# A decoder layer on 8 cores: early loads in halves, self-attention scores over 32 rows, maxima subtracted on GpSimd, fills in another order

## The chip, the cores and the metric

The kernel runs on the 8 cores of one Trainium2 chip, two batch rows on each; the cores don't talk to each other. A core has TensorE (PE), VectorE (DVE), ScalarE (ACT), GpSimd (POOL) and SyncE (SP), which issues the loads here. The metric is device time in microseconds of the slowest core. A run of this kernel is one call; the time before is the median of three.

## What is computed

One pre-norm decoder layer: self-attention with a distance penalty, cross-attention to a context of 722 rows, and 16 experts with top-6 gates; 16 batch rows of 100 tokens, width 512, 16 heads of 32.

```
x = x + attn(layernorm(x))            # below
x = x + xattn(layernorm(x), ctx)      # softmax(q k' / sqrt(32)) v, projected
x = x + ffn(layernorm(x))             # router, top 6 of 16, gated sum of x @ expert_w[e]

# attn
logits = einsum('bhqd,bhkd->bhqk', q, k) / sqrt(32)
logits = logits - softplus(decay_alpha)[:, None, None] * abs(i - j)
out = einsum('bhqk,bhkd->bhqd', softmax(logits), v)
out = out.transpose(0, 2, 1, 3).reshape(B, T, D) @ out_w.T + out_b
```

## The kernel before

Every engine has its own program, written out by hand, and the programs meet in counting semaphores. An engine does its instructions strictly in the order written. Weights and context come in float32, are split into a high and a low half-precision part (ScalarE writes the high part; VectorE the low part of weights, GpSimd the low part of the context), and a product of two such pairs is three matmuls (`product`).

Loads all go on SP's queue, one behind another, in the order of `PIECES`: three self-attention weight blocks (`qkv` 0 to 2), the context of batch row 0 in two halves (`ctx0`), the cross-attention's key and value weights (`xqkv` 1, 2), the output weights (`wo`), the query weights (`xqkv` 0), the context of row 1. Small inputs stand between them; the bias rows (`rows`, 606 KB) and the router's weights stand ahead of `ctx0`. There are four raw buffers, so a load from the fifth on waits until the piece four before it is split.

First stage: layer norm of the tokens, turned by TensorE; queries and keys as rows of heads (`qk_out`, `keys_out`), where keys are spread into a cleared array `kbd` that has each head's 32 rows in a block of its own, so that one matmul over 128 rows gives four heads' scores; values (`values`, `v_out`). ScalarE evacuates the last two keys behind its split of `ctx0`.

Second stage, from "F1" on: self-attention, in four parts m (half the heads of one batch row): `scores`, `logits` (adds the penalty and takes the maximum), `exponentials` (one activation for each head, which subtracts the maximum and adds up the row), `invert_sums`, `scale_probs` on GpSimd, `turn_probs`, `attend`, `project_out`. Between them TensorE does fills: products of the cross-attention's keys ("K", u, half; 1.85 us each) and values ("V", b, chunk). `FILL_AT` says which fill stands at which point (F1 to F10 here, then M0 to M4, then the steps, each step named by unit and chunk). Fills use two PSUM banks in turn, so a fill waits for the evacuation (ScalarE high part, VectorE low part, `evacuate`) of the fill two before it. Then come the second layer norm, the cross-attention's queries (the query product), fill point F10, and the load of `QS`, the stacked queries.

Third stage: 48 steps (8 units of 6 chunks) of cross-attention, with fills of the second batch row and expert products dealt into the steps (`DEALT`: first point, parts per unit of work, the work), then the router and the experts.

## Time and profile before

| what | value |
|---|---|
| median of 3 runs | 254.1 us (252.64 to 257.03) |
| the profiled execution's own time | 253.72 us |
| span on its slowest core (core 0) | 251.9 us |
| spans of the 8 cores | 246.2 to 251.9 us |
| busy in the span: PE, DVE, ACT, POOL | 89%, 70%, 60%, 52% |
| DMA, mean over the span | 146 GB/s |

The span runs from the first to the last instruction of a core; the time has 1.8 us around it. Busy shares are means over stages with different limits, so the stage at hand has to be read by itself, by windows, by the chain of waits (which work ended last, step by step) and by each engine's timeline, where the idle time ahead of an instruction and what ended it stand in brackets at the end of a row. Two fifths of the span lie ahead of the steps.

### The profile page before, as it was taken

To read this page: it belongs to the slowest core of one execution; us is meant where nothing else is said; L and a number is where in the kernel's file an instruction comes from. 1 tells how busy PE (TensorE), PEld (TensorE's weight loads), DVE (VectorE), ACT (ScalarE), POOL (GpSimd) and SP (SyncE) were. 2 spreads that over 40 slices of the span, in tenths; PEclk is the share of its full clock that TensorE was granted. 3 is DMA by queue.
4 is the path that set the end of the run, shared out by engine and by line. 5 is a ranking of instruction groups with operands and counts; after the bars stand their busy time and mean duration, and the time that the engine had idled before them with its cause. 6 is when DMAs were issued, how large, how long until landed. Compare 5 with 4: busy or idle time off the path is not lost.

```text
span 251.9 us, 6387 instructions; the slowest of 8 cores (246.2 to 251.9 us)
## 1 busy us (share of the span) xinstructions
PE 223.5 (89%) x2564; PEld 169.4 (67%) x2564; DVE 175.9 (70%) x314; ACT 151.1 (60%) x370; POOL 130.2 (52%) x133
## 2 busy tenths in 40 slices
PE   7576799999999799898998987898899699999994
PEld 3375346564586465675555655787779599999893
DVE  1746699587353467777888786897536894999743
ACT  2746899995472147787977877779524460951000
POOL 5089725621345014655656554567479508309593
PEclk9889999999999999999999997999999999999999
DMA  5999783300996995009927990000396059470001
GB/s 148 272 281 281 298 314 120 117 0 23 130 283 162 125 190 217 0 5 139 275 98 100 172 393 18 0 3 4 50 333 254 1 110 390 164 311 0 3 0 65
DMA packets 11752, 36.83 MB, mean 146 GB/s; under 512 B 5506, under 2 KB 6274, under 8 KB 8778
## 3 DMA queue, kind: packets, MB, share of 16 engines
q1 hardware_dynamic: 11724, 36.44, 52.9%
q8 instruction: 20, 0.33, 0.5%
q14 instruction: 8, 0.07, 0.1%
HBM read 30.96 MB, written 0.42 MB: 125 GB/s over the span
## 4 chain that ended last, share of the span: by engine, by line
PE 35%; DVE 19%; DMA 16%; ACT 14%; POOL 6%; issue 6%; SPq 3%; POOLq 1%; DVEq 0%; ACTq 0%
PE psum L1221 24%; DVE ew_lo L862 8%; DMA raw<-ctx 7%; DMA raw<-expert_w 6%; POOL acc L612 4%; ACT P_hi L828 3%; PE psum L1420 3%; DVE negm L1078 3%; ACT ew_hi L645 3%; ACT P L829 2%; DMA QS<-qx_hi 2%; POOL P_lo L598 2%; PE psum L1477 2%; PE psum L1446 1%; ACT probs L721 1%
## 5 line engine op out<-in xcount | busy, mean ns | idle before, releaser
L598 POOL TENSOR_TENSOR P_lo<-P,P_hi 128x400 f16<-128x400 f32 (+1 forms) x48 | 46.1, 961 | 46.1 <-ACT P L829 46.1
L1221 PE MATMUL psum<-nT_hi,ew_hi 128*128 128x100 f16 (+1 forms) x368 | 66.5, 224 | 1.1 <-DVE tmp L975 0.6
L1221 PE MATMUL psum<-nT_hi,ew_lo 128*128 128x100 f16 (+1 forms) x368 | 66.6, 224 | 0.0
L1221 PE MATMUL psum<-nT_lo,ew_hi 128*128 128x100 f16 (+1 forms) x368 | 66.5, 224 | 0.0
L862 DVE SCALAR_TENSOR_TENSOR ew_lo<-raw,ew_hi 128x512 f16<-128x512 f32 x64 | 49.4, 810 | 7.6 <-ACT ew_hi L645 7.5
L645 ACT ACTIVATE ew_hi<-raw 128x512 f16<-128x512 f32 x64 | 37.5, 628 | 15.5 <-DMA raw<-expert_w 10.6
L612 POOL TENSOR_TENSOR acc<-acc,tmp 128x800 f32<-128x800 f32 (+1 forms) x15 | 24.9, 1663 | 24.0 <-DVE tmp L975 22.1
L1221 PEld LDWEIGHTS psum<-nT_hi,ew_hi 128*128 128x128 f16 x368 | 36.0, 98 | 1.6 <-DVE tmp L975 0.8
L1221 PEld LDWEIGHTS psum<-nT_lo,ew_hi 128*128 128x128 f16 x368 | 36.0, 98 | 0.1
L1221 PEld LDWEIGHTS psum<-nT_hi,ew_lo 128*128 128x128 f16 x368 | 36.0, 98 | 0.0
L1078 DVE TENSOR_REDUCE negm<-psum 100x1 f16<-100x722 f32 x32 | 29.1, 908 | 7.6 <-PE psum L1420 7.1
L828 ACT ACTIVATE P_hi<-psum 128x400 f16<-128x400 f32 (+1 forms) x48 | 24.4, 507 | 14.1 <-PE psum L1477 13.6
L829 ACT ACTIVATE P<-psum 128x400 f32<-128x400 f32 (+1 forms) x48 | 24.3, 507 | 0.0
L1420 PE MATMUL psum<-KS,QS 96*100 96x361 f16 x64 | 15.6, 326 | 8.9 <-DVE negm L1078 7.5
L562 POOL TENSOR_TENSOR ctx_lo<-raw,ctx_hi 128x722 f16<-128x722 f32 x8 | 12.3, 1560 | 19.7 <-ACT ctx_hi L645 19.7
L1221 PE MATMUL psum<-ctx_hi,wx_hi 128*128 128x361 f16 x64 | 20.3, 317 | 0.6 <-DVE wx_lo L862 0.6
L1221 PE MATMUL psum<-ctx_hi,wx_lo 128*128 128x361 f16 x64 | 20.3, 317 | 0.0
L1221 PE MATMUL psum<-ctx_lo,wx_hi 128*128 128x361 f16 x64 | 20.2, 316 | 0.0
L1446 PE MATMUL psum<-VA,P_hi 128*128 128x65 f16 (+1 forms) x192 | 17.5, 193 | 1.1 <-POOL P_lo L598 1.0
L1221 PE MATMUL psum<-wx_hi,ctx_hi 128*128 128x512 f16 (+1 forms) x48 | 18.2, 379 | 0.0
L1221 PE MATMUL psum<-wx_lo,ctx_hi 128*128 128x512 f16 (+1 forms) x48 | 18.2, 379 | 0.0
L1221 PE MATMUL psum<-wx_hi,ctx_lo 128*128 128x512 f16 (+1 forms) x48 | 18.2, 379 | 0.0
(158 smaller groups left out, 506.4 us busy)
## 6 DMA issues: line engine op xcount, KB each, us to landing
raw<-expert_w SPq DMA_DIRECT2D x16, 1024.0 KB, 11.8
raw<-xqkv_w SPq DMA_DIRECT2D x3, 1024.0 KB, 8.8
raw<-ctx SPq DMA_DIRECT2D x4, 722.0 KB, 9.4
KS<-k_hi SPq DMA_DIRECT2D x8, 361.0 KB, 7.7
raw<-qkv_w SPq DMA_DIRECT2D x2, 1024.0 KB, 13.9
KS<-k_lo SPq DMA_DIRECT2D x4, 361.0 KB, 10.2
raw<-qkv_w SPq DMA_DIRECT2D x2, 512.0 KB, 7.4
raw<-out_w SPq DMA_DIRECT2D x1, 1024.0 KB, 5.8
```

Of the source, the lines that this page charges most:

```text
L562: pool.tensor_tensor(lo[:, kd, :], raw_of(piece)[:, kd, :], hi[:, kd, :], ALU.subtract).then_inc(split_lo_pool, 1)
L598: pool.tensor_tensor(P_lo[r][0:m, 0:HB * T], P32[r][0:m, :], P_hi[r][0:m, 0:HB * T], ALU.subtract).then_inc(p_los, 1)
L612: pool.tensor_tensor(a, a, t, ALU.add).then_inc(e_add, 1)
L645: last = act.activation(split_of(piece)[0][:, kd, :], raw_of(piece)[:, kd, :], ACT.Copy, scale=weight_scale(piece))
L828: act.activation(P_hi[r][0:m, 0:HB * T], bank(4 + n % 2, m, HB * T), ACT.Exp, scale=SCALE)
L829: act.activation(P32[r][0:m, :], bank(4 + n % 2, m, HB * T), ACT.Exp, scale=SCALE).then_inc(p_exp, 1)
L862: dve.scalar_tensor_tensor(out=lo[:, kd, :], in0=raw_of(piece)[:, kd, :], scalar=weight_scale(piece), in1=hi[:, kd, :], op0=ALU.mult, op1= ...
L1078: dve.tensor_reduce(negm[:, h:h + 1], psum[0:T, bk:bk + 2, 0:SH], AX.XY, ALU.max, negate=True).then_inc(max_rd, 1)
L1221: mm = pe.matmul(dst, a, b, start=(n == 0), stop=(n == 3 * KD - 1), skip_group_check=parts > 1)
L1420: mm = pe.matmul(bank(max_bank(h) + i, T, SH), QS[0:SROWS, j, f, tokens(b)], KS[u // 2 % 2][0:SROWS, j, u % 2, SH * i:SH * i + SH], start= ...
L1446: pe.matmul(psum[:, 6 + u % 2, o:o + VW], P_hi[r][0:m, q], VA[b][0:m, c, h, :], start=(c == 0 and j == 0), stop=False, skip_group_check=True)
L1477: mm = pe.matmul(psum[0:m, 4 + n % 2, j * T:j * T + T], KS[u // 2 % 2][:, j, u % 2, c * P:c * P + m], QS[:, j, f, tokens(b)], start=True, ...
```

## The change

- **Loads.** The input comes in two loads, one for each batch row. The weight blocks `qkv` 0, 1, 2 and `xqkv` 1 come in two halves each, with a semaphore for the first half, and ScalarE splits half by half. Of the bias rows only the value bias (columns 0 to 511) stays ahead of `ctx0`; the others and the router's weights follow `xqkv` 2.
- **Start.** 15 warm-up matmuls instead of 20, and 3 behind each turning of tokens. The layer norm of the first row goes ahead alone. The query product does its first half of the sum for all four blocks, then the second.
- **Scores.** Keys are evacuated whole (`kT`, one activation each on ScalarE; VectorE's part and the clearing of `kbd` are gone), and scores are 16 matmuls over 32 rows for each batch row, each group of rows into a bank of its own. Both value products stand behind the scores of batch row 0. Heads are kept in another order (`probs`, `pT`, `decay_bias`), and the penalty is 4 GpSimd instructions instead of 16.
- **Softmax.** GpSimd subtracts the maxima (`subtract_max`), one activation makes the exponentials of a part, VectorE adds up the rows.
- **Fills.** Points F1 to F13, one fill to a point at first, keys 0 to 2 ahead of the values. Keys 3 now stand ahead of the query product; keys 4 at the point behind it (F13); keys 5 at M0 to M3, the first value of row 1 at M4, keys 6 and 7 in thirds over the first two units.

```diff
-WARM_UP = 20
+WARM_UP = 15
+WARM_BETWEEN = 3
+HALVED = [("qkv", 0), ("qkv", 1), ("qkv", 2), ("xqkv", 1)]
 DEALT = [
-    ("M0", 2, [("K", 4, 0), ("K", 4, 1)]),
-    ("M4", 1, [("K", 5, 0)]),
-    ((0, 0), 2, [("K", 5, 1), ("V", 1, 0), ("K", 6, 0), ("K", 6, 1), ("K", 7, 0), ("K", 7, 1)]),
+    ("M0", 2, [("K", 5, 0), ("K", 5, 1)]),
+    ("M4", 1, [("V", 1, 0)]),
+    ((0, 0), 3, [("K", 6, 0), ("K", 6, 1), ("K", 7, 0), ("K", 7, 1)]),
...
-        ("F1", [("K", 0, 0), ("K", 0, 1)]), ("F2", [("K", 1, 0)]), ("F3", [("K", 1, 1)]), ("F4", [("V", 0, 0)]),
-        ("F5", [("V", 0, 1)]), ("F6", [("V", 0, 2)]), ("F7", [("V", 0, 3)]), ("F8", [("V", 0, 4), ("K", 2, 0)]),
-        ("F9", [("K", 2, 1)]), ("F10", [("K", 3, 0), ("K", 3, 1), ("V", 0, 5)])):
+        ("F1", [("K", 0, 0)]), ("F2", [("K", 0, 1)]), ("F3", [("K", 1, 0)]), ("F4", [("K", 1, 1)]), ("F5", [("K", 2, 0)]),
+        ("F6", [("K", 2, 1)]), ("F7", [("V", 0, 0)]), ("F8", [("V", 0, 1)]), ("F9", [("V", 0, 2)]), ("F10", [("V", 0, 3)]),
+        ("F11", [("V", 0, 4), ("K", 3, 0)]), ("F12", [("K", 3, 1)]),
+        ("F13", [("V", 0, 5), ("K", 4, 0), ("K", 4, 1)])):
...
-            sp.dma_start(rows[:], row_bias).then_inc(rows_ld, 16)
+            sp.dma_start(vb_row, row_bias[:, 0:D]).then_inc(vb_ld, 16)
+            for piece in range(3, PIECE["xqkv", 2] + 1):
+                load(piece)
+            sp.dma_start(rows[:, D:], row_bias[:, D:]).then_inc(rows_ld, 16)
             sp.dma_start(router_raw[:], router_w).then_inc(router_ld, 16)
...
+            def subtract_max(m):
+                pool.wait_ge(s1_max, m + 1)
+                with_heads(m, sm_max, ALU.add).then_inc(s1_sub, 1)
...
-                for h in range(hf * H // 2, (hf + 1) * H // 2):
-                    pr = probs[b][:, h // HB, (h % HB) * T:(h % HB + 1) * T]
-                    last = act.activation(pr, pr, ACT.Exp, bias=sm_max[b][:, h:h + 1], accum_out=sm_sum[b][:, h:h + 1])
+                act.wait_ge(s1_sub, m + 1)
+                act.activation(pr, pr, ACT.Exp).then_inc(s1_exp, 1)
...
             def invert_sums(m):
                 dve.wait_ge(s1_exp, m + 1)
+                dve.tensor_reduce(sm_sum[b][:, half(hf)], by_head(b)[:, half(hf), :], AX.X, ALU.add).then_inc(s1_sum, 1)
...
+                for f in range(KD):
+                    for j in range(HB):
+                        r = slice(HD * j, HD * j + HD)
+                        mm = pe.matmul(psum[0:T, SCORE_BANK + j, f * T:f * T + T], qT[r, f, tokens(b)],
+                                       kT[r, f, tokens(b)], start=True, stop=True)
...
-            values(0)
             pe.wait_ge(qk_ev, KD)
             pe.wait_ge(k_ev, KD)
-            pe.wait_ge(k_ev2, KD)
             scores(0)
+            values(0)
+            values(1)
+            pe.wait_ge(s1_t, 2)
             scores(1)
-            values(1)
-            scores(2)
-            pe.wait_ge(s1_t, 1)
-            scores(3)
+            fill("F1")
+            fill("F2")
+            fill("F3")
             pe.wait_ge(v_ev, LB)
-            fill("F1")
             turn_probs(0)
-            fill("F2")
+            fill("F4")
             turn_probs(1)
```

What the change moves, on three engines. VectorE between the second pair of logits and the first fills, before (`V_161` is the value row of batch row 1, `wx_lo` the low part of key or value weights, `k_lo` a key fill's evacuation, `RECIPROCAL` the inverse of a part's sums):

```order
L925 SCALAR_TENSOR_TENSOR V_161<-psum,rows 100x512
L862 SCALAR_TENSOR_TENSOR wx_lo<-raw_93,wx_hi 128x512 x4
L948 RECIPROCAL sm_sum_74<-sm_sum_74 100x8
L939 SCALAR_TENSOR_TENSOR probs_156<-psum,decay_bias 100x800
L942 TENSOR_REDUCE sm_max_73<-probs_156 100x8
L939 SCALAR_TENSOR_TENSOR probs_156<-psum,decay_bias 100x800
L942 TENSOR_REDUCE sm_max_73<-probs_156 100x8
L948 RECIPROCAL sm_sum_74<-sm_sum_74 100x8
L991 SCALAR_TENSOR_TENSOR k_lo<-psum,k_hi 128x361 x2
L862 SCALAR_TENSOR_TENSOR wx_lo<-raw_94,wx_hi 128x512 x4
```

and now, at the same place (`sm_max` a part's maxima, `TENSOR_REDUCE sm_sum` the new sums):

```order
L875 SCALAR_TENSOR_TENSOR wx_lo<-raw_93,wx_hi 128x512 x4
L945 TENSOR_REDUCE sm_max_72<-probs_155 100x8 x2
L939 SCALAR_TENSOR_TENSOR probs_156<-psum,decay_bias 100x800 x2
L996 SCALAR_TENSOR_TENSOR k_lo<-psum,k_hi 128x361
L926 SCALAR_TENSOR_TENSOR V_160<-psum,rows 100x512
L996 SCALAR_TENSOR_TENSOR k_lo<-psum,k_hi 128x361
L926 SCALAR_TENSOR_TENSOR V_161<-psum,rows 100x512
L951 TENSOR_REDUCE sm_sum_74<-probs_155 100x8
L953 RECIPROCAL sm_sum_74<-sm_sum_74 100x8
L996 SCALAR_TENSOR_TENSOR k_lo<-psum,k_hi 128x361
```

Both of the first part's reciprocals stood ahead of the first key evacuation; the first now stands behind two of them and both value rows, with a sum ahead of it.

GpSimd between the context and the second batch row's context, before (`sm_sum` rows are `scale_probs`, `X<-X,rows` adds the bias):

```order
L537 TENSOR_SCALAR decay_bias<-neg_dist,softplus 100x100 x16
L562 TENSOR_TENSOR ctx_lo<-raw_95,ctx_hi 128x722 x2
L562 TENSOR_TENSOR ctx_lo<-raw_92,ctx_hi 128x722 x2
L550 TENSOR_TENSOR probs_155<-probs_155,sm_sum_74 100x800 x2
L543 TENSOR_TENSOR X<-X,rows 100x512
```

and now:

```order
L543 TENSOR_TENSOR decay_bias<-neg_dist,softplus 100x400 x4
L574 TENSOR_TENSOR ctx_lo<-raw_95,ctx_hi 128x722 x2
L574 TENSOR_TENSOR ctx_lo<-raw_92,ctx_hi 128x722 x2
L555 TENSOR_TENSOR probs_155<-probs_155,sm_max_72 100x800 x2
L555 TENSOR_TENSOR probs_155<-probs_155,sm_sum_74 100x800 x2
L555 TENSOR_TENSOR probs_156<-probs_156,sm_max_73 100x800 x2
L550 TENSOR_TENSOR X<-X,rows 100x512
```

Two subtractions (`sm_max`) come ahead of each batch row's scalings.

ScalarE around the load of the context, before (`kbd` is half of a key's evacuation, `ctx_hi<-raw_95` the first half of `ctx0`):

```order
L645 ACTIVATE wqkv_hi<-raw_94 128x512 x4
L692 ACTIVATE qT<-psum,qkb_col 128x200 x2
L697 ACTIVATE kbd<-psum,qkb_col 32x2x100 x4
L645 ACTIVATE ctx_hi<-raw_95 128x722 x2
L697 ACTIVATE kbd<-psum,qkb_col 32x2x100 x4
```

and now:

```order
L661 ACTIVATE wqkv_hi<-raw_94 128x512 x2
L711 ACTIVATE qT<-psum,qkb_col 128x200 x2
L661 ACTIVATE wqkv_hi<-raw_94 128x512 x2
L711 ACTIVATE kT<-psum,qkb_col 128x200 x2
L661 ACTIVATE ctx_hi<-raw_95 128x722 x2
L711 ACTIVATE kT<-psum,qkb_col 128x200 x2
```

The last two keys still stand behind the first half of the context, in two instructions instead of four.

## Rows read from the trace of the kernel before

**Rows 1.** Cores: us from the first to the last instruction, mean granted clock
```profile
core 0: 251.9 us, clock 0.986
core 1: 246.2 us, clock 0.990
```

**Rows 2.** Chain of waits, core 0: start us, us, engine, output, line, instructions
```profile
35.37 2.42 DVE wx_lo L862 x4
...
37.92 3.86 PE psum L1221 x24
...
51.40 2.59 PE psum L1221 x12
...
90.33 1.95 PE psum L1221 x12
```

**Rows 3.** Chain of waits, core 1
```profile
7.68 14.44 DMA raw<-ctx
...
34.26 3.86 PE psum L1221 x24
```

**Rows 4.** Load of the bias rows; timeline of ScalarE, core 0 (start, us, ..., [idle before])
```profile
rows<-row_bias SPq DMA_DIRECT2D x1, 606.2 KB
...
15.85 2.19 ACT L645 ACTIVATE wqkv_hi<-raw 128x512 f16<-128x512 f32 x4 [2.67 <-DMA raw<-qkv_w]
...
20.31 2.19 ACT L645 ACTIVATE wqkv_hi<-raw 128x512 f16<-128x512 f32 x4 [1.64 <-DMA raw<-qkv_w]
...
22.40 0.72 ACT L692 ACTIVATE qT<-psum,qkb_col 128x200 f32<-128x200 f32 x2
...
25.79 1.50 ACT L645 ACTIVATE ctx_hi<-raw 128x722 f16<-128x722 f32 x2 [1.06 <-DMA raw<-ctx]
```

**Rows 5.** Windows, core 0: length, busy of PE, PEld, DVE, ACT, POOL; clock, DMA
```profile
37.90:72.80 34.90, 34.60 (x261) 20.68 (x262) 24.38 (x43) 27.36 (x82) 12.35 (x9) 1.00 0.45 88
...
92.10:102.10 10.00, 10.00 (x98) 6.41 (x96) 7.06 (x9) 7.86 (x18) 4.71 (x5) 1.00 0.51 202
...
102.10:113.10 11.00, 9.89 (x123) 7.08 (x121) 8.92 (x16) 8.94 (x22) 6.58 (x7) 1.00 0.01 1
...
113.10:123.60 10.50, 9.56 (x112) 5.94 (x110) 8.21 (x15) 8.61 (x22) 5.98 (x7) 1.00 1.04 156
...
134.10:144.80 10.70, 9.12 (x108) 6.14 (x107) 9.12 (x15) 8.65 (x21) 6.49 (x8) 1.00 1.02 157
```

**Rows 6.** Timelines of ScalarE, VectorE and GpSimd, core 0: a fill's evacuation, softmax steps
```profile
80.79 0.47 ACT L752 ACTIVATE k_hi<-psum 128x361 f16<-128x361 f32 x1 [1.38 <-PE psum L1221]
...
81.30 0.53 DVE L991 SCALAR_TENSOR_TENSOR k_lo<-psum,k_hi 128x361 f16<-128x361 f32 x1 [1.31 <-ACT k_hi L752]
...
34.67 0.69 DVE L925 SCALAR_TENSOR_TENSOR V<-psum,rows 100x512 f32<-100x512 f32 x1
...
38.77 0.99 DVE L942 TENSOR_REDUCE sm_max<-probs 100x8 f32<-100x800 f32 x1
...
41.59 0.19 DVE L948 RECIPROCAL sm_sum<-sm_sum 100x8 f32<-100x8 f32 x1
...
41.87 1.52 POOL L550 TENSOR_TENSOR probs<-probs,sm_sum 100x800 f32<-100x800 f32 x1 [2.38 <-DVE sm_sum L948]
```

**Rows 7.** Timeline of TensorE, core 0: scores and first attention product
```profile
29.14 2.90 PE L1267 MATMUL psum<-kbd,qT 128*100 128x400 f32 x8 [1.46 <-ACT kbd L697]
...
47.12 0.89 PE L1290 MATMUL psum<-pT,V 100*32 100x100 f32 x32 [0.28 <-ACT pT L728]
```

**Rows 8.** Core 4: the same scores; window over them, granted clock behind POOL
```profile
27.42 4.59 PE L1267 MATMUL psum<-kbd,qT 128*100 128x400 f32 x8 [1.92 <-ACT kbd L697]
...
27.80:31.00 3.20, 3.20 (x6) 1.46 (x5) 0.80 (x1) 3.12 (x6) 3.00 (x3) 0.50 0.65 202
```

**Rows 9.** Timelines of VectorE and GpSimd, core 0: both at once
```profile
42.76 4.06 DVE L862 SCALAR_TENSOR_TENSOR wx_lo<-raw,wx_hi 128x512 f16<-128x512 f32 x4
...
43.35 1.72 POOL L543 TENSOR_TENSOR X<-X,rows 100x512 f32<-100x512 f32 x1
```

296 lines of the change are left out of this document (150 added, 146 removed).

## The prediction

> **What bounds the kernel now.** I read the cores first, since the time is that of the slowest: core 0 ends at 251.9 us, core 1 at 246.2 [rows 1]. The chain of waits says why they differ. On core 0 ScalarE starts the first half of the context of batch 0 at 25.79, having waited for its load [rows 4]; on core 1 that load lands at 7.68 + 14.44 = 22.12 [rows 3], 3.7 us earlier. The first fill (a product of the cross-attention's keys) starts at 37.92 on core 0 [rows 2] and at 34.26 on core 1 [rows 3]: the same 3.7 us. So up to the first fill a late load is simply passed on, and most of it reaches the end.
>
> Next the windows. From 37.9 to 72.8, first fill to the query product, TensorE is busy 34.60 of 34.90 us [rows 5]: there it is the bound, and what is added to it there is paid in full. In the first unit of cross-attention it is busy 10.00 of 10.00; in the second 9.89 of 11.0, in the third 9.56 of 10.5, in the fifth 9.12 of 10.7 [rows 5]. So only the first unit is bound by TensorE alone: the fifth has hardly a fill left and is no shorter.
>
> **Part by part.** I follow core 0 and add up against the profiled execution's own time, 253.72 us (span 251.9 and 1.8 around it); the median of the runs is 254.1, so the two agree within 0.4.
>
> *Start: input in two loads, 15 warm-ups and 3 after each turn, queries by halves.* Nothing: the key product needs the second weight block, which ScalarE got only at 15.85 after waiting for its load [rows 4], and the total of bytes ahead of it is unchanged. If that cover were gone it would be worth at most the wait of 2.67 us in that row.
>
> *Loads.* Of the 606.2 KB of bias rows [rows 4] only the first 512 of 1552 columns, 200 KB, still go ahead of the context; 406 KB and the 32 KB of router weights go behind. From 20.31 to 25.79 [rows 4] 606 + 32 + 722 = 1360 KB landed, 248 KB/us, so 438 KB are 1.8 us; at the mean rate since the start (4945 KB by 25.79, 192 KB/us) they are 2.3 us. I take **-2.3** (1.8 to 2.3), since the rows are the slower part.
>
> *From the context to the scores.* Before: 25.79 to 29.14 [rows 4, 7], 3.35 us, namely two splits in 1.50, four 32-row writes of keys, and the first matmul. Now two splits and two full evacuations at 0.72 / 2 = 0.36 each [rows 4]: 1.50 + 0.72 + 0.1 = 2.3. **-1.05.**
>
> *From the scores to the first fill.* Before 37.92 - 29.14 = 8.78. Now TensorE does scores(0), both value products, scores(1), then the fill. A value product has the shape of the 12 matmuls that take 2.59 [rows 2]; two are 5.2. The scores s of one batch are not in the trace in their new form: 16 heads over 32 rows each. Upper bound: they run one behind another; 16 x 100 columns are as many as the 4 x 400 that one batch had before in 2.90 [rows 7]. Lower bound: four at a time, like the attention product, 16 heads on 32 columns each in 0.89 [rows 7]. Adjacent heads lie in different rows of the array and write different banks, so I take 0.95. Then 2 x 0.95 + 5.2 = 7.1: **-1.7** (-1.8 to +2.2). VectorE is ready sooner: 0.95, two passes like the reduce at 0.99 [rows 6] and the low parts at 2.42 [rows 2], 5.4 in all.
> The Trainium skill, "TensorE: Matmul & The Clock Gate", section "Why this matters for your kernels", gives four 32-row tiles side by side as 3.07 times one behind another; by an estimate from it s would be 2.9 / 3.07 = 0.94, and the sum as above. No run here shows it yet.
>
> *TensorE's clock.* The last key product now follows the evacuation of qT 2 and 3, which follows the first half of the third weight block; between 15.85 and 20.31 [rows 4] that half lands near 18.1, plus 1.1 of split, 0.7 of evacuation and two products makes about 21. Scores start at 25.79 - 2.3 + 2.3 = 25.8. The value product that filled this gap is now behind the scores, so TensorE idles 4 to 5 us. On core 4 an idle time of 1.92 us ahead of the scores was enough: the granted clock there was 0.50, 1.2 GHz, from 27.8 to 31.0, and the 8 matmuls took 4.59 instead of 2.90 [rows 8, 7]. I take that price once: **+1.7** (0 to 1.7).
> The Trainium skill, the same page, section "HAM oscillation — how this bites in real kernels", warns of just this: gaps in which the array waits put it back to half clock, gap after gap. By it the price is paid; core 0, idle 1.46 us before the same scores, kept its clock [rows 7].
>
> *The fills up to the query product.* Two more key fills (3 0 and 3 1) stand ahead of it. Two fills take 3.86 including the tail [rows 2], 3.7 without: **+3.7**. Then a wait. TensorE turns the first probabilities behind fill F3. They need their sums, and VectorE now has the sum behind its evacuation of F2 and behind the second value row: from the end of F2, k_hi and k_lo until 81.83 from 80.79 plus 0.2 (1.24 in all), the value row 0.62 (0.69 less its overlap), the sum 0.95 (a reduce of that size takes 0.99), the reciprocal 0.19, GpSimd's scaling 1.52, 0.1 of signals [rows 6]: 4.6. F3 covers 1.85. **+2.8** of idle TensorE (+2.5 to +3.0), whatever the head start is. Before, the first reciprocal stood ahead of every evacuation and nobody waited.
> GpSimd's subtractions, four of 1.52 like the scalings [rows 6], and the exponentials, one per half at about 1.50 / 2 x 800 / 722 = 0.83 [rows 4] instead of eight, lie beside F1 and F2: the exponentials are done about 1.5 us before VectorE comes to the sum. Without that cover it would cost 1.5. What ScalarE saves, about 8 us, is worth no more than the 0.30 that TensorE idled here. Later the same queues meet once more: the low parts of the value weights now stand ahead of the evacuation of F5, which F7 needs; alone they take 2.42 [rows 2], beside GpSimd's bias addition 4.06 [rows 9]. **+0.5** (0 to 1.4). Idle time that was there: **-0.3**.
>
> *Queries to steps.* F13 has as much as F10 had, and the wait for the query stack behind it stays. At M4 a value fill (2.59) replaces the key fill (1.95) ahead of the first step: **+0.7**. In the first two units a third of a key fill per step replaces halves: 2.6 and 1.85 us less for TensorE. The second unit I put at the third's 10.5 instead of 11.0; the first, bound by TensorE, gains up to 10.0 - 7.86 (ScalarE's share [rows 5]), and I take 0.8, as the other units stay above 10 with TensorE less busy. **-1.3** (-0.3 to -4.4).
>
> *Off the path:* 4 decay products instead of 16; the clearing of the padded keys.
>
> **Sum:** -2.3 - 1.05 - 1.7 + 1.7 + 3.7 + 2.8 + 0.5 - 0.3 + 0.7 - 1.3 = +2.75, so 256.5 us. The head start of about 3.4 us is used up by two fills and a stall; less is left for the steps, but those are only partly bound by fills.
>
> **Rivals.**
> 1. *The clock stays up in the gap.* Core 0 speaks for it, the longer gap against it. 256.5 - 1.7 = 254.8.
> 2. *The clock falls twice*, also in the 2.8 us wait at F3, longer than core 4's. 256.5 + 1.7 = 258.2.
> 3. *Scores not side by side* (ends slower). Each head has its own weights of 100 columns to load, and if they queue, s is 2.9 and the first fill comes 3.9 us later: 260.4. It decides from s = 2.3 on, where 2 x 1.35 us brings the sum past 259.2. For it: only a page and another tiling speak for the lower bound.
> 4. *The steps were waiting for fills.* Both units give back 4.4 in place of 1.3, the clock holds and nothing stalls at F5: 256.5 - 3.1 - 1.7 - 0.5 = 251.2. If the stall at F3 vanishes too: 248.4. Against it: the fifth unit, and VectorE's order.
> 5. *The change doesn't bring the context forward* (the bytes behind it were not what it waited for): 256.5 + 2.3 = 258.8. Against it: 5.5 us for 1360 KB.
>
> **How the numbers follow.** Forecast 0.40, rival 1 0.17, rival 2 0.13, rival 3 0.12, rival 4 0.13 (0.08 of it under 249), rival 5 0.05. A measurement of this kernel tells about 2% from no change: 249.0 to 259.2. Slower takes rival 3 and some of rivals 2 and 5 on top of other late terms: 0.19. Faster 0.09, the rest 0.72. The range 251.2 to 260.5 takes in rival 4 without its last step and rival 3, and leaves some 0.15 out.
>
> **What would show it.** In the profile after: context split at 23.5; scores near 25.8 and 0.9 long (x32), 2.7 or more if rival 3 holds; granted clock 0.50 behind them; first fill at 34.5; TensorE idle 2.5 to 3 us ahead of the first turning of probabilities, released by GpSimd; query product 1.5 to 4 us later than 72.8; first unit of steps about 9.2. I am wrong if TensorE doesn't idle at F3, or if the first two units together take under 19 us.

## The result, and the profile after

The changed kernel takes 260.75 us (median; 260.18 to 260.85), the kernel before in the same session 253.37: a ratio of 1.0291, 95% interval 1.0248 to 1.0335. It is slower, by 7.4 us, where 256.5 and no change were forecast. The profiled execution took 260.18 us, 6.5 more than the one of before. In several of the runs below pairs of cores spent some 160 us at a mean clock near 0.8, with kernels of either kind; such cores and executions are left out, and a run without a ratio is read by its stages.

Cores after, three of eight (span, mean granted clock); before: [rows 1].

```profile
core 0: 254.4 us, clock 0.985
...
core 6: 258.2 us, clock 0.966
core 7: 252.6 us, clock 0.980
```

The slowest core is another one, and it has the lowest clock. So it is in all four executions of the changed kernel: the slowest core is 6, 4, 1 and 3, each time the one with the lowest mean clock, 0.966 or 0.967 of 258.2 to 259.0 us, which is 8.5 to 8.8 us lost. I follow core 6 and take core 7 for comparison. TensorE, core 6 (start, us, ..., idle time ahead in brackets); the rows that answer in the kernel before are [rows 2, 7]:

```profile
22.68 1.67 PE L1287 MATMUL psum<-kT,qT 32*100 32x100 f32 x32 [2.54 <-ACT kT L711]
...
31.89 0.96 PE L1287 MATMUL psum<-kT,qT 32*100 32x100 f32 x32
...
41.16 0.86 PE L1299 MATMUL psum<-ident,probs 100*100 100x100 f32 x8 [2.66 <-issue]
...
67.42 0.42 PE L1231 MATMUL psum<-wop_hi,attT_hi 128*100 128x512 f16 x1 [1.08 <-DVE attT_lo L957]
```

The scores start earlier than on any core before, and at full clock they take 0.96 us: the heads lie side by side, four at a time, as assumed, and rival 3 is out. Ahead of the first scores TensorE idles 2.54 us here (0.80 to 2.76 over the eight cores), ahead of the first turning 2.66 (2.40 to 2.67). Windows of core 6 over the times behind these two gaps (length, busy of PE, PEld, DVE, ACT, POOL, granted clock, DMA):

```profile
22.00:24.00 2.00, 1.32 (x32) 1.35 (x32) 0.00 (x0) 1.92 (x4) 2.00 (x2) 0.54 1.01 341
24.00:26.00 2.00, 2.00 (x15) 0.98 (x9) 1.51 (x2) 1.65 (x4) 2.00 (x3) 0.50 0.97 398
26.00:28.00 2.00, 2.00 (x6) 1.04 (x5) 2.00 (x4) 0.77 (x2) 2.00 (x1) 0.50 0.95 279
28.00:30.00 2.00, 2.00 (x8) 1.04 (x7) 2.00 (x4) 1.07 (x3) 2.00 (x1) 0.76 1.05 259
...
42.00:44.00 2.00, 2.00 (x11) 1.14 (x9) 0.00 (x0) 0.61 (x2) 2.00 (x2) 0.66 0.00 0
44.00:46.00 2.00, 2.00 (x12) 1.62 (x10) 0.52 (x2) 0.82 (x2) 0.07 (x1) 0.50 0.00 0
```

One minus the clock, times the length, is the time that a fall takes away: 3.4 us behind the first gap, 1.7 behind the second. Each fall on each core, before and after, takes 1.7 us or twice that, but for those at the end of the span. Core 6 has two more single ones, from 110 and from 158 us, 8.5 in all without the one at its end. Behind the wait for the first turning the clock falls on cores 1 to 6 and stays up on 0 and 7. The length of the wait doesn't tell them apart: it is 2.40 us on cores 0, 1, 2 and 4, and 2.46 on 3 and 7.

VectorE and GpSimd of core 6, two timelines; before, the same splits took 2.42 us, or 4.06 beside GpSimd [rows 2, 9], and a scaling 1.52 [rows 6]:

```profile
38.24 0.97 DVE L951 TENSOR_REDUCE sm_sum<-probs 100x8 f32<-100x800 f32 x1
39.25 0.20 DVE L953 RECIPROCAL sm_sum<-sm_sum 100x8 f32<-100x8 f32 x1
...
46.83 2.49 DVE L875 SCALAR_TENSOR_TENSOR wx_lo<-raw,wx_hi 128x512 f16<-128x512 f32 x4
...
54.05 4.27 DVE L875 SCALAR_TENSOR_TENSOR wop_lo<-raw,wop_hi 128x512 f16<-128x512 f32 x4
...
59.44 1.37 DVE L1059 TENSOR_SCALAR rT_hi<-router_raw 128x64 f16<-128x64 f32 x1
```

```profile
39.53 3.05 POOL L555 TENSOR_TENSOR probs<-probs,sm_sum 100x800 f32<-100x800 f32 x2 [6.38 <-DVE sm_sum L953]
...
46.99 3.71 POOL L555 TENSOR_TENSOR probs<-probs,sm_max 100x800 f32<-100x800 f32 x1 [2.92 <-DVE sm_max L945]
...
54.60 1.97 POOL L555 TENSOR_TENSOR probs<-probs,sm_sum 100x800 f32<-100x800 f32 x1
...
59.21 3.06 POOL L574 TENSOR_TENSOR ctx_lo<-raw,ctx_hi 128x722 f16<-128x722 f32 x2 [2.64 <-ACT ctx_hi L661]
```

The first two rows of VectorE and the first of GpSimd are the stall as forecast: sum at 38.24, reciprocal, scaling from 39.53, and turning at 41.16. The others are a collision: the subtraction at 46.99 ends at 50.70, 1.4 us behind the split beside it (46.83 + 2.49 = 49.32), nearly its 1.52 alone, so it ran behind the split; the split at 54.05 stretches from about 2.5 to 4.27, and 64 columns of the router's weights take 1.37 us beside the context's split (0.18 in the kernel before). TensorE, core 7, where the clock stayed up and the two waits that follow from it can be read alone:

```profile
50.70 0.89 PE L1299 MATMUL psum<-ident,probs 100*100 100x100 f32 x8 [0.62 <-POOL probs L555]
...
64.67 0.42 PE L1231 MATMUL psum<-wop_hi,attT_hi 128*100 128x512 f16 x1 [1.09 <-DVE attT_lo L957]
```

**By stage.** Worked out from TensorE's timelines, means over the undisturbed cores of each profiled execution. The marks are the starts of the first fill (F), the first turning of probabilities (T), the query product (Q), the first turning of maxima (M), the fourth (the first three units lie between these two), the last value product (the later units end there), and the end of the span. "Clock lost" is one minus the clock, over the whole span. Q to M is 17.3 in every run but stall_warm.

| run | cores | F | F to T | F to Q | first 3 units | later units | behind | span | clock lost |
|---|---|---|---|---|---|---|---|---|---|
| before | 8 | 36.0 | 3.7 | 34.9 | 30.7 | 58.7 | 71.6 | 249.1 | 3.1 |
| after | 8 | 31.3 | 8.4 | 44.2 | 30.0 | 59.3 | 72.8 | 254.9 | 5.1 |
| sums_early | 6 | 32.5 | 7.4 | 42.4 | 30.2 | 58.9 | 72.8 | 254.0 | 4.9 |
| stall_warm | 8 | 31.2 | 8.4 | 43.2 | 30.0 | 58.7 | 73.4 | 256.5 | 4.7 |
| keys_back | 6 | 31.7 | 8.4 | 48.9 | 30.7 | 58.4 | 72.8 | 259.7 | 7.4 |
| softmax_back | 4 | 31.2 | 8.7 | 46.7 | 29.8 | 58.4 | 72.7 | 256.0 | 4.0 |
| pool_order | 6 | 32.2 | 8.4 | 49.1 | 30.0 | 58.5 | 72.4 | 259.4 | 8.2 |
| dve_order | 4 | 31.3 | 8.4 | 43.4 | 30.1 | 58.6 | 72.7 | 253.5 | 5.5 |
| early_chain | 8 | 32.3 | 6.1 | 41.5 | 29.8 | 58.5 | 72.7 | 252.1 | 3.6 |
| reorder | 8 | 32.1 | 7.5 | 41.1 | 29.8 | 59.3 | 73.7 | 253.2 | 5.5 |
| loads_before | 8 | 33.3 | 3.7 | 34.9 | 30.7 | 58.6 | 71.6 | 246.3 | 1.8 |
| fills_before | 8 | 37.6 | 3.7 | 39.2 | 29.8 | 59.0 | 71.6 | 254.6 | 5.1 |
| softmax_before | 8 | 36.5 | 4.1 | 37.9 | 30.7 | 58.6 | 71.9 | 252.9 | 4.8 |
| early_only | 8 | 32.9 | 5.6 | 36.8 | 30.7 | 58.7 | 73.8 | 250.1 | 4.9 |
| early_fitted | 8 | 31.2 | 3.7 | 36.3 | 30.7 | 58.8 | 74.1 | 248.3 | 2.8 |
| loads_again | 8 | 33.7 | 3.7 | 34.9 | 30.7 | 58.7 | 71.5 | 246.7 | 3.2 |
| input_two | 6 | 33.9 | 3.7 | 34.9 | 30.7 | 58.9 | 71.4 | 247.1 | 5.0 |
| input_one | 6 | 31.4 | 8.4 | 44.3 | 29.8 | 59.4 | 73.6 | 255.8 | 5.8 |

From before to after: first fill 4.7 us earlier, first fill to query product 9.3 longer, units 0.7 shorter and 0.6 longer, the rest 1.3 longer: 5.9 in the mean core (each rounded by itself), 6.3 from slowest to slowest.

### The profile page after: what moved, and what is told of

Read it like the earlier page. It is cut to its first block, busy times and chain, and to the rows that moved or that the text cites. A ratio compares the mean times of both kernels' runs of the same rounds, so it can differ in the third digit from the quotient of the medians.

```text
span 258.2 us, 6415 instructions; the slowest of 8 cores (251.6 to 258.2 us)
## 1 busy us (share of the span) xinstructions
PE 225.4 (87%) x2613; PEld 170.3 (66%) x2613; DVE 180.6 (70%) x310; ACT 141.9 (55%) x306; POOL 133.0 (51%) x124
## 4 chain that ended last, share of the span: by engine, by line
PE 32%; DVE 25%; POOL 11%; ACT 10%; issue 10%; DMA 7%; SPq 3%; POOLq 1%; DVEq 0%; ACTq 0%
PE psum L1231 22%; DVE ew_lo L875 8%; POOL acc L628 6%; DMA raw<-ctx 5%; DVE negm L1088 4%; POOL probs L555 3%; PE psum L1439 3%; ACT P_hi L841 3%; ACT P L842 2%; DMA QS<-qx_hi 2%; ACT ew_hi L661 2%; DVE wop_lo L875 2%; PE psum L1496 2%; POOL P_lo L614 1%; PE psum L1465 1%
## 5 line engine op out<-in xcount | busy, mean ns | idle before, releaser
L875 DVE SCALAR_TENSOR_TENSOR ew_lo<-raw,ew_hi 128x512 f16<-128x512 f32 x64 | 50.4, 828 | 8.2 <-ACT ew_hi L661 8.1
L1088 DVE TENSOR_REDUCE negm<-psum 100x1 f16<-100x722 f32 x32 | 29.1, 908 | 10.6 <-PE psum L1439 10.3
L1439 PE MATMUL psum<-KS,QS 96*100 96x361 f16 x64 | 16.2, 336 | 10.5 <-DVE negm L1088 8.9
L1231 PE MATMUL psum<-ctx_hi,wx_lo 128*128 128x361 f16 x64 | 21.2, 331 | 0.0
L1231 PE MATMUL psum<-ctx_hi,wx_hi 128*128 128x361 f16 x64 | 21.0, 328 | 0.0
L1231 PE MATMUL psum<-ctx_lo,wx_hi 128*128 128x361 f16 x64 | 20.8, 326 | 0.0
L574 POOL TENSOR_TENSOR ctx_lo<-raw,ctx_hi 128x722 f16<-128x722 f32 x8 | 15.4, 1948 | 7.4 <-ACT ctx_hi L661 7.4
L980 DVE TENSOR_TENSOR tmp<-psum,gateB 128x800 f32<-128x800 f32 (+1 forms) x15 | 11.7, 794 | 9.7 <-POOL acc L628 6.6
```

Source lines behind the costliest of these rows:

```text
L574: pool.tensor_tensor(lo[:, kd, :], raw_of(piece)[:, kd, :], hi[:, kd, :], ALU.subtract).then_inc(split_lo_pool, 1)
L875: dve.scalar_tensor_tensor(out=lo[:, kd, :], in0=raw_of(piece)[:, kd, :], scalar=weight_scale(piece), in1=hi[:, kd, :], op0=ALU.mult, op1= ...
L980: return dve.tensor_tensor(t, src, g, ALU.mult)
L1088: dve.tensor_reduce(negm[:, h:h + 1], psum[0:T, bk:bk + 2, 0:SH], AX.XY, ALU.max, negate=True).then_inc(max_rd, 1)
L1231: mm = pe.matmul(dst, a, b, start=(n == 0), stop=(n == 3 * KD - 1), skip_group_check=parts > 1)
L1439: mm = pe.matmul(bank(max_bank(h) + i, T, SH), QS[0:SROWS, j, f, tokens(b)], KS[u // 2 % 2][0:SROWS, j, u % 2, SH * i:SH * i + SH], start= ...
```

## Experiments, parts put alone into the kernel before

**loads_before, loads_again.** The loads alone (halves of `qkv` 1, 2, `xqkv` 1; most bias rows and the router's weights later).

```
...
-            sp.dma_start(rows[:], row_bias).then_inc(rows_ld, 16)
-            sp.dma_start(router_raw[:], router_w).then_inc(router_ld, 16)
-            for piece in range(3, PIECE["ctx1", 1] + 1):
+            sp.dma_start(vb_row, row_bias[:, 0:D]).then_inc(vb_ld, 16)
+            for piece in range(3, PIECE["xqkv", 2] + 1):
+                load(piece)
+            sp.dma_start(rows[:, D:], row_bias[:, D:]).then_inc(rows_ld, 16)
...
```

> The kernel before with the loads of the change alone: weight blocks qkv 1, 2 and xqkv 1 in halves with ScalarE splitting half by half, only the value bias ahead of the context, the other bias rows and the router's weights behind xqkv 2. Nothing of the scores, softmax and fills changes. Theory A (the early gain of the change is that of its loads, and the rest of the change gives it back): first fill 3 to 4 us earlier than in the kernel before, and as that kernel has hardly an idle PE behind it, the end is 3 to 4 us earlier too: 253.4 - 3.5 = 250 us. Rival D (the early gain comes from the scores over 32 rows and the order of the products): first fill under 1 us earlier, 253 us.

> The same kernel as the run loads_before (the kernel before with the loads of the change alone), timed beside early_fitted on one chip: 251.7 us and a ratio of 0.988 again; query product at 68 us on all cores.

Measured 0.9876 (0.9797 to 0.9955) and 0.9943 (0.9904 to 0.9981) of the kernel before, 251.7 us both times: clearly faster than the changed kernel, and 0.6 to 1.2% below the kernel before, less than the 2% that would be called faster. Core 0 of loads_before, TensorE:

```profile
24.72 2.90 PE L1281 MATMUL psum<-kbd,qT 128*100 128x400 f32 x8 [0.41 <-issue]
...
33.49 0.31 PE L1235 MATMUL psum<-ctx_hi,wx_hi 128*128 128x361 f16 x1 [0.59 <-DVE wx_lo L875]
```

The scores start at 24.1 to 24.9 on all eight cores; before, they ran from 25.5 to 29.1. The loads do not only come earlier, they end the spread between the cores. The stage behind is unchanged at 34.9, and the gain of the first fill, 2.7 us in the mean where 3 to 4 were expected (2.3 in loads_again), arrives whole at the end. Rival D (the gain is that of the scores) falls.

**fills_before.** Two key fills more ahead of the query product, the changed kernel's fills from M0 on.

```
...
-("F8", [("V", 0, 4), ("K", 2, 0)]), ("F9", [("K", 2, 1)]), ("F10", [("K", 3, 0), ("K", 3, 1), ("V", 0, 5)])
+("F8", [("V", 0, 4), ("K", 2, 0), ("K", 2, 1)]), ("F9", [("K", 3, 0), ("K", 3, 1)]),
+("F10", [("V", 0, 5), ("K", 4, 0), ("K", 4, 1)])
```

> The kernel before with one change: two more key fills ahead of the query product (at F8 and F9), key fills 4 behind it, and the changed kernel's fills from M0 on. Theory A (the step of the forecast for these fills: 3.7 us ahead of the query product, 0.7 at M4, 0.9 to 1.3 back in the first units): query product 3.7 us later than in the kernel before, first three units 0.9 shorter, time 253.5 + 3.5 = 257 us. Theory E (fills ahead of the query product cover waits in the changed kernel; in the kernel before PE has none there): the same 257 us. Rival H (fills can be moved between the stages at no cost): 253.5 us.

1.0180 (1.0098 to 1.0262), 258.4 us. First fill to query product grows by 4.4 us, the first units (with the longer M4) shrink by 0.9: +3.5 by stages, as expected here, though the first of the two is 0.7 over its 3.7. Fills can't be moved at no cost (H falls): the units were only partly waiting for them.

**softmax_before.** The new softmax alone.

```
+            subtract_max(0)
+            subtract_max(1)
             scale_probs(0)
+            subtract_max(2)
+            subtract_max(3)
             scale_probs(1)
...
```

> The kernel before with one change, the softmax of the changed one: GpSimd subtracts the maxima (4 x 1.52 us), one activation makes the exponentials of a part (0.86 us instead of 8 of 0.27), VectorE adds up the rows (4 x 0.98 us); the order of the rest is kept. Theory E: on VectorE the sums and on GpSimd the subtractions lie beside low-part splits, the split of the output weights or of xqkv 2 goes from 2.5 and 4.1 to over 5 us, PE gets waits of 2 us or more ahead of the second row's turning or products, and with them falls of the granted clock: 256 to 258 us. Rival I (the relief of ScalarE outweighs it): 252 to 253.5 us.

1.0138 (1.0068 to 1.0208), 257.3 us: 3.0 us more up to the query product. On core 0, TensorE, VectorE and GpSimd:

```profile
43.60 0.33 PE L1232 MATMUL psum<-ctx_hi,wx_hi 128*128 128x361 f16 x1 [1.83 <-DVE k_lo L1002]
```

```profile
43.90 4.62 DVE L871 SCALAR_TENSOR_TENSOR wx_lo<-raw,wx_hi 128x512 f16<-128x512 f32 x4
```

```profile
43.57 1.52 POOL L558 TENSOR_TENSOR probs<-probs,sm_sum 100x800 f32<-100x800 f32 x1
...
45.05 1.71 POOL L543 TENSOR_TENSOR X<-X,rows 100x512 f32<-100x512 f32 x1
```

The second sum pushes a fill's evacuation back and TensorE waits 1.83 us where it didn't wait, on six of eight cores; on cores 0, 2 and 4 a fall of the clock follows, on 1, 5 and 6 none. ScalarE's relief buys nothing (I falls).

**early_only.** The changed kernel's loads, start and scores, with the softmax, fills and order of before.

```
+            values(0)
             pe.wait_ge(qk_ev, KD)
             pe.wait_ge(k_ev, KD)
             scores(0)
-            values(0)
             values(1)
-
             pe.wait_ge(s1_t, 2)
             scores(1)
+            pe.wait_ge(v_ev, LB)
             fill("F1")
+            turn_probs(0)
             fill("F2")
...
```

> The changed kernel with its loads, its start and its scores over 32 rows, but the softmax, the fills and the order behind the scores of the kernel before (one value product ahead of the first scores too). Theory E (the early parts of the change gain, the new softmax and its order lose it again because VectorE and GpSimd take turns): scores near 24 us, first fill at 31 to 32 us (33 in the run loads_before, whose scores over 128 rows take 5.5 us of PE instead of 1.8), then 34.9 us to the query product as in the kernel before: 66 to 67 us against 68.1 in loads_before; time 249 to 250 us. Rival G (the new scores bring nothing, since the first fill then waits for the low part of the key weights or the first turning for the softmax): query product at 68 us or later, time 251.5 to 253 us.

1.0042 (0.9995 to 1.0088): even with the kernel before, where both theories had it faster. TensorE of core 2, and windows:

```profile
33.33 0.33 PE L1221 MATMUL psum<-ctx_hi,wx_hi 128*128 128x361 f16 x1 [3.66 <-DVE V L921]
```

```profile
33.00:35.00 2.00, 1.67 (x8) 0.90 (x9) 1.97 (x4) 2.00 (x7) 1.52 (x1) 0.71 0.95 349
35.00:37.00 2.00, 2.00 (x8) 1.03 (x7) 1.97 (x3) 1.03 (x3) 0.00 (x0) 0.50 0.96 342
```

The saving became a wait of 3.7 us for the second value row, behind the low part of the key weights, and the clock fell behind it on all eight cores. That wait stood in my own order, so I took it away (lines against early_only):

**early_fitted.**

```
             scores(1)
-            pe.wait_ge(v_ev, LB)
+            keep_warm(0, qx_hi, 7)
             fill("F1")
+            fill("F1b")
+            pe.wait_ge(v_ev, LB)
             turn_probs(0)
...
-            largest(1)
-            dve.wait_ge(vb_ld, 16)
-            v_out(0)
             split_piece("xqkv", 1)
+            largest(1)
```

> The run early_only (loads, start and scores of the change; softmax and fills of the kernel before), mended where it waited 3.7 us ahead of the first fill: the wait for the value rows stands behind the first fills, on VectorE the low part of xqkv 1 stands ahead of the second maxima, the first sums ahead of the value rows, ScalarE evacuates the first fill ahead of the second exponentials, and 7 warm-up matmuls (1.2 us) fill the gap behind the second scores. Theory E (the new scores save 3.7 us of PE, and early_only lost them to a wait of its own order and the clock fall behind it): first fill at 29.5 to 30.5 us, query product at 65 to 66 us against 68.1 in the run loads_before, time 248.5 to 249.5 us, faster than loads_before. Rival G (the first fill and the first turning are held by the chain logits, maxima, exponentials and by the low part of the key weights, so that shorter scores only lengthen a wait): query product at 67.5 to 69 us, time 251 to 252.5 us, no better than loads_before.

1.0022 (0.9983 to 1.0060), against 0.9943 for the loads alone beside it. The query product is at 67.5 in the mean, 1 us ahead of loads_again where 2 to 3 were expected, and rival G is nearer. Core 4 (0, 6 and 7 are like it), GpSimd and TensorE:

```profile
22.25 9.22 POOL L573 TENSOR_TENSOR ctx_lo<-raw,ctx_hi 128x722 f16<-128x722 f32 x4 [0.56 <-ACT ctx_hi L656]
```

```profile
31.53 0.33 PE L1223 MATMUL psum<-ctx_hi,wx_hi 128*128 128x361 f16 x1 [1.57 <-POOL ctx_lo L573]
```

On these four cores the fill now waits for GpSimd's low part of the context, 9.22 us where it takes 6.1 in loads_before and 6.1 to 6.2 on the other four; the key weights' split (27.57 to 30.05) lies beside its last quarter, which takes 4.68 of the 9.22. Of TensorE time saved in the scores (two times 2.9 less two times 0.96, 3.9 us) little reaches the query product, and 2.6 us are lost behind the last unit (below).

## Experiments, single edits in the changed kernel

**stall_warm.**

```
             fill("F3")
+            pe.wait_ge(s1_t, 4)
+            keep_warm(WARM_UP_BANK, qx_hi, WARM_UP)
             pe.wait_ge(v_ev, LB)
```

> The changed kernel with 15 warm-up matmuls (0.167 us each, 2.5 us) between the third fill and the first turning, where PE waits 2.66 to 2.84 us; nothing else moves. It keeps the stall and takes the idle time alone away. Theory A: the first turning stays where it was, 8.4 us behind the first fill, but no stretch of 0.50 between 38 and 46 us on any core, and the slowest core gets 1.7 us back: 259.0 us. Theory B and C (the clock is not what decides the slowest core): 260.5 to 261 us.

Core 0, TensorE and windows:

```profile
35.82 2.70 PE L1251 MATMUL psum<-qx_hi 128*128 128x400 f16 x15
...
86.50 0.79 PE L1441 MATMUL psum<-KS,QS 96*100 96x361 f16 x2 [2.75 <-DMA QS<-qx_hi]
```

```profile
38.00:40.00 2.00, 2.00 (x18) 1.42 (x16) 1.05 (x2) 0.90 (x2) 1.99 (x3) 1.00 0.06 24
...
86.00:88.00 2.00, 1.50 (x6) 0.81 (x7) 0.68 (x1) 0.00 (x0) 0.00 (x0) 0.65 1.04 117
88.00:90.00 2.00, 2.00 (x8) 1.16 (x7) 0.50 (x2) 0.00 (x0) 0.00 (x0) 0.50 1.04 117
```

With the gap filled no core fell there (six of eight did), so the gap is the cause of that fall. Its price shows in the stage: first fill to query product is 43.2 us on all eight cores here, as on cores 0 and 7 of after, while cores 1 to 6 of after, which fell, took 44.2 to 44.8. But nothing was gained at the end: 261.6 us in a single execution. The stacked queries landed 1.3 us later on the cores (TensorE waits 2.4 to 3.3 us for them, 1.3 to 1.4 in after), and the clock fell in that wait on seven of eight, not on core 1, which waited longest; Q to M is 20.0 here. Why that load took longer isn't known, so what that fall costs in the end time wasn't measured.

**sums_early, early_chain.** The first sums earlier; then the first maxima too, ahead of the low part of the key weights.

```
             split_piece("xqkv", 2)
-            evacuate("F1")
             exponentials(0)
-            evacuate("F2")
             exponentials(1)
+            evacuate("F1")
+            evacuate("F2")
...
             logits(2)
+            invert_sums(0)
             logits(3)
...
```

> The changed kernel with another order of three steps alone: ScalarE makes both first exponentials ahead of the first fill's evacuation, VectorE adds up and inverts the first sums between the two logits of batch row 1, and both value rows stand ahead of the second fill's evacuation. Theory A (PE waits 2.7 to 2.8 us ahead of the first turning because the first sums are queued behind fill evacuations, and that gap lowers the granted clock on most cores, 1.7 us of lost time each): the first turning starts about 5.6 us behind the first fill instead of 8.37, no stretch of 0.50 between 38 and 46 us, time 260.75 - 2.8 - 1.7 = 256.2 us. Theory B (VectorE and GpSimd slow each other from 46 us on, and the stall only moves there): the first turning is earlier, the query product is not, 259.5 to 260.5 us. Theory C (the two key fills ahead of the query product are nearly the whole loss): the stall is refilled by later waits, 260 us.

> The changed kernel with the first softmax earlier: VectorE takes the maxima of parts 0 and 1 ahead of the low part of xqkv 1, sums of part 0 between the logits of row 1, maxima of parts 2 and 3 ahead of the fourth fill's evacuation; ScalarE makes the exponentials of parts 0 and 1 ahead of the first evacuation, and that of part 3 ahead of splitting the output weights. In the run sums_early the first sum still waited 0.75 us on VectorE for the exponential, because the maxima stood behind the low part of xqkv 1 (4.1 to 4.3 us beside GpSimd). Theory A and E: the first turning starts 5.6 to 6 us behind the first fill (8.37 in the changed kernel, 5.8 to 6.4 on the better cores of sums_early), and the turning of part 2 no longer waits: query product 3 us earlier than in the changed kernel, undisturbed cores 251 to 252 us in the mean, time 256.5 us. Rival B (VectorE and GpSimd only shift their collision): query product within 1 us of the changed kernel's 74.3 to 77, time 260 us.

In sums_early the stall shrank by 1 us in the mean (8.4 to 7.4) and not by 2.8. On core 6 the third fill now waited for the first one's evacuation, since VectorE waited 0.75 us for the exponential with the rest of its queue behind it (TensorE, then VectorE):

```profile
35.38 0.33 PE L1231 MATMUL psum<-ctx_hi,wx_hi 128*128 128x361 f16 x1 [2.02 <-DVE k_lo L996]
```

```profile
32.80 0.98 DVE L951 TENSOR_REDUCE sm_sum<-probs 100x8 f32<-100x800 f32 x1 [0.75 <-ACT probs L732]
```

In early_chain it shrank by 2.3 us and the query product came 1.7 earlier (3 were expected); the mean core gained 2.8, but its slowest still had 257.3 (259.4 us in a single execution, 256.5 expected). Theories A and E agree on this and B (only a shift) falls by half: part of it moved on, to a new wait of 1.2 us at the fill behind the first attention product on all cores, and the 1.1 us at the second output product stay.

**dve_order.** Router's split behind F13, first residual behind the low part of the second attended row.

```
+            evacuate("F9")
+            attended_lo(1)
             dve.wait_ge(out_mm, 1)
             residual(0, bank(OUT_BANK, T), ln1.bias, res1)
             statistics(ln2, 0)
-            evacuate("F9")
-            attended_lo(1)
...
```

> The changed kernel with two moves on VectorE: the router's split (1.4 + 1.5 us beside GpSimd's context split in the changed kernel, 0.2 + 0.2 alone) behind F13, and the first residual and its statistics (1.6 us) behind the low part of the second attended row. Theory E: the wait of 1.1 us ahead of the second output product is gone, query product 1.0 to 1.3 us earlier than in the changed kernel (18.7 us behind the first output product instead of 19.5), mean over undisturbed cores 1 us lower than the 254.9 of the changed kernel, time 259.5 us. Rival J (the wait moves to the layer norm, which needs that residual): query product unchanged, 260.5 us.

The wait of 1.1 is gone, and from the first output product to the query product it is 18.3 us instead of 19.5 on the four cores of the table; 257.4 us in a single execution. Rival J falls.

**pool_order.**

```
-            pool.wait_ge(rows_ld, 16)
-            add_bias(ln1, 0, ob_row)
             scale_probs(2)
-            add_bias(ln1, 1, ob_row)
             scale_probs(3)
+            pool.wait_ge(rows_ld, 16)
+            add_bias(ln1, 0, ob_row)
+            add_bias(ln1, 1, ob_row)
```

> The changed kernel with one change of order on GpSimd: the scalings of parts 2 and 3 ahead of the two additions of the output bias, which stood between and ahead of them. Theory E (behind the first turning the chain of parts 2 and 3, maxima, subtraction, sums, scaling, runs over VectorE and GpSimd, which take turns, and that chain and not PE's work sets the query product): the scaling of part 2 ends 1.26 us earlier, that of part 3 2.5 us, the wait ahead of the second part's products at F7 and F10 (0.8 + 1.25 us) shrinks by 1 us, time 259.5 to 260 us. Theory A (the stall and the clock alone): no change, 260.5 to 261 us.

A miss on the other side: 1.0513 (1.0441 to 1.0585) of the kernel before, 267.0 us where 259.5 to 260 were expected; first fill to query product is 4.9 us longer than in the changed kernel. Core 0, VectorE, GpSimd and TensorE:

```profile
53.08 8.94 DVE L875 SCALAR_TENSOR_TENSOR wop_lo<-raw,wop_hi 128x512 f16<-128x512 f32 x4
```

```profile
53.24 1.86 POOL L555 TENSOR_TENSOR probs<-probs,sm_sum 100x800 f32<-100x800 f32 x1 [1.72 <-DVE sm_sum L953]
55.06 3.40 POOL L550 TENSOR_TENSOR X<-X,rows 100x512 f32<-100x512 f32 x2
58.42 3.05 POOL L574 TENSOR_TENSOR ctx_lo<-raw,ctx_hi 128x722 f16<-128x722 f32 x2
```

```profile
62.07 0.66 PE L1231 MATMUL psum<-wop_hi,attT_hi 128*100 128x512 f16 x1 [3.84 <-DVE wop_lo L875]
```

With GpSimd busy without a break for 8.2 us, a split that takes 2.5 alone took 8.94, and TensorE waited 3.84 us for it and lost its clock there, on all six cores. Alone the five instructions on GpSimd would take 1.5 + 2.5 + 3.05 and the split 2.5, 9.6 in all: the two engines work nearly one behind the other. The Trainium skill, "SBUF — State Buffer", section "SBUF: two separate sides", says this of a port that the two share: whoever starts first has it for the whole instruction. The trace agrees that the two don't overlap and goes further: the last of the split's four instructions took 4.77 us, until three GpSimd instructions in a row were done, and not one.

**reorder.** early_chain, pool_order, dve_order and a value product ahead of the first scores.

```
+            values(0)
             pe.wait_ge(qk_ev, KD)
             pe.wait_ge(k_ev, KD)
             scores(0)
-            values(0)
```

> The run early_chain with three more edits: value product 0 ahead of the scores of row 0 (PE waits 0.8 to 2.5 us there in the changed kernel), the order on GpSimd of the run pool_order, and on VectorE the router's split behind F13 and the first residual and its statistics behind the low part of the second attended row, for which PE waited 1.1 us. Theory A and E together: no stretch of 0.50 between 22 and 46 us, waits behind the first fill under 1.5 us in all, query product 5 us earlier than in the changed kernel, time 255 us. Theory F (the granted clock falls at some gap anyway, as in the run stall_warm, where the fall left the first turning and came at the load of the stacked queries instead): the mean over cores is 5 us lower, the slowest core's time only 3: 257.5 us.

The query product came 2.4 us earlier than in after (5 were expected), the mean core gained 1.7, and the slowest had 258.7: falls at 30 to 34 us on six cores, behind a new wait ahead of the first fill, 2.7 us on six cores and 5.4 to 5.8 on two. None of the theories is met.

**keys_back.** The old amounts of fills; F5 and F9 are left empty.

```
...
-("F5", [("K", 2, 0)]), ("F6", [("K", 2, 1)]), ("F7", [("V", 0, 0)]), ("F8", [("V", 0, 1)]), ("F9", [("V", 0, 2)]), ...
+("F6", [("K", 2, 0)]), ("F7", [("K", 2, 1)]), ("F8", [("V", 0, 0)]), ("F10", [("V", 0, 1)]), ...
```

> The changed kernel with the fills' amounts of the kernel before: key fills 3 behind the query product again, key fills 4 at M0 to M3, six fills over the first two units; F5 and F9 are left without a fill, the order of keys ahead of values stays. Theory A: the query product is 3.7 us earlier, M4 0.7 shorter, the first three units 0.9 longer: 260.75 - 3.6 = 257.2 us, with the stall ahead of the first turning unchanged. Theory C (this is nearly the whole loss): 253.5 to 254.5 us. A rival on the other side (fills in the steps cost as much as those ahead of them, so that moving them is neutral): 260.5 us.

All were wrong: with 3.7 us of fills less, first fill to query product is 4.7 us longer. TensorE, VectorE and GpSimd, core 0:

```profile
39.05 1.54 PE L1299 MATMUL psum<-ident,probs 100*100 100x100 f32 x8 [2.46 <-issue]
51.85 0.96 PE L1299 MATMUL psum<-ident,probs 100*100 100x100 f32 x8 [3.20 <-POOL probs L555]
65.95 0.47 PE L1231 MATMUL psum<-wop_hi,attT_hi 128*100 128x512 f16 x1 [2.13 <-DVE attT_lo L957]
```

```profile
58.67 5.22 DVE L875 SCALAR_TENSOR_TENSOR wx_lo<-raw,wx_hi 128x512 f16<-128x512 f32 x4
```

```profile
59.28 7.54 POOL L574 TENSOR_TENSOR ctx_lo<-raw,ctx_hi 128x722 f16<-128x722 f32 x4 [4.33 <-ACT ctx_hi L661]
```

The waits that core 7 showed as 0.62 and 1.09 are 3.20 and 2.13 here (5.8 on three cores), each with a fall of the clock behind on core 0 (clock lost 7.4 in place of 5.1). The split of the query weights, 2.48 us in after, takes 5.22 here on every core, since GpSimd now splits the second row's context in one stretch beside it. So fewer fills did not make this stage shorter; it fits a stage that is paced by the chain of VectorE and GpSimd and not by TensorE's work. But such a chain alone would leave the query product where it was: that it comes later is clock and a new collision, and how much of the 4.7 each is was not measured.

**softmax_back.** The old softmax in the changed kernel's order.

```
...
-                act.activation(pr, pr, ACT.Exp).then_inc(s1_exp, 1)
...
+                for h in range(hf * H // 2, (hf + 1) * H // 2):
+                    pr = probs[b][:, h // KD, (h % KD) * T:(h % KD + 1) * T]
+                    last = act.activation(pr, pr, ACT.Exp, bias=sm_max[b][:, h:h + 1], accum_out=sm_sum[b][:, h:h + 1])
...
```

> The changed kernel with the softmax of the kernel before: ScalarE subtracts the maximum and adds up the row in one activation for each head (8 for a part), no subtraction on GpSimd and no sum on VectorE; all else is the changed kernel. Theory A: VectorE loses 4 sums of 0.97 us and GpSimd 4 subtractions of 1.52, ScalarE gets 4 x (2.2 - 0.86) us; the stall ahead of the first turning is 2.0 instead of 2.8 us, the two later waits of together 2.0 us at F7 and F10 halve, the clock falls stay: 260.75 - 0.8 - 1.0 = 259.0 us. Theory B (what VectorE and GpSimd take from each other is the loss): 254.5 to 256 us. Theory C: 260.5 us.

The query product came 2.4 us later, in the mean of four cores; all three theories had it earlier or unchanged. The old softmax needs the old order: here eight exponentials stand between a fill and its evacuation, and TensorE waits 1.8 to 1.9 us for it ahead of a value fill. So the price of the new softmax depends on the order around it, 3.0 us in the old one.

**input_two, input_one.** The input in two loads in loads_before (lines against it); in one load in the changed kernel.

```
-            sp.dma_start(X[:], x_in).then_inc(x_ld, 16)
+            for b in range(LB):
+                sp.dma_start(X[:, b, :], x_in[:, b, :]).then_inc(x_ld, 16)
...
```

> The run loads_before with one edit: the input comes in two loads, one for each batch row, as in the changed kernel, and VectorE waits for both. In the changed kernel the small write of the gates to memory takes 3 to 4.3 us from issue until the loads behind it are issued on most cores, against 1.35 to 1.4 in the kernel before and in loads_before, and the stretch behind the last unit is 1.3 us longer. Theory K (the number of loads ahead on SP's queue decides how long that later write takes): 3 us or more on most cores, 1.3 us or more longer behind the last unit, time 253 us. Theory L (it is something of the rest of the start): 1.35 us, 251.7 us as loads_before.

> The changed kernel with one edit: the input in a single load again. Theory K: the write of the gates takes 1.4 us on all cores, the stretch behind the last unit is 1.3 us shorter (71.6 instead of 72.8 in the mean), time 259 us. Theory L: 3 to 4 us as in the changed kernel, 260.5 us.

Theory K falls on both sides: 71.4 behind the last unit with two loads (251.6 us in a single execution), 73.6 with one; the write takes 1.34 to 1.39 us with two loads, and still 3.0 to 3.4 on five of eight cores with one.

## Why the prediction was wrong

It was wrong by 4.25 us, 0.25 beyond its range, and on the wrong side of 2%. By its own steps, against the means of the table:

| step | forecast | measured |
|---|---|---|
| start and loads, to the scores, to the first fill, one fall | -3.35 | -4.7 |
| first fill to query product | +6.7 | +9.3 |
| M4 and first units | -0.6 | -0.7 |
| later units | 0 | +0.6 |
| behind the last unit | 0 | +1.3 |
| sum | +2.75 | +5.9 |

**Right.** Loads to scores, -3.35: the scores start 3.5 us earlier (27.0 to 23.5). s of 0.95: 0.96. The stall ahead of the first turning, +2.8: first fill to first turning 8.36 less three fills of 1.85, 2.8. Two fills, +3.7, and M4 with the units, -0.6, together +3.1: alone they make +3.5 (fills_before).

**The clock, +1.7 once at the scores: the step that failed on the slowest core, which is the time.** I priced the wait ahead of the first turning at its own 2.8 us and left the fall behind it to a rival of 0.13; I placed the one fall at the scores, on every core. The trace has it the other way: at the scores on two cores of eight, behind the stall on six. In the mean that is 0.6 us (1.7 on core 5 and 3.4 on core 6, over eight; before, 0.2) where 1.7 stood, which is why the first fill was earlier than forecast, and 1.3 (six times 1.7 over eight) where nothing stood. With the falls in the late units (below) the clock took 2.0 us more than before in the mean, near the 1.7, but not where I had put it; the slowest core had three times 1.7 in the early stages and lost 8.8 in all, 5.4 more than the slowest before.

Two readings led there. TensorE was to idle 4 to 5 us ahead of the scores; it idled 0.8 to 2.8, since the key products ended at 20.1 to 23.4 us, not all at about 21, and the scores started at 23.5 us in the mean, not at 25.8. And I took core 4's 1.92 us as a wait that is enough for a fall, while core 2 of the same execution waited longer ahead of the same scores and kept its clock (TensorE, before):

```profile
27.61 2.90 PE L1267 MATMUL psum<-kbd,qT 128*100 128x400 f32 x8 [2.00 <-ACT kbd L697]
```

The Trainium skill, "TensorE: Matmul & The Clock Gate", section "HAM oscillation — how this bites in real kernels", tells of a kernel that falls in each of its waits for a load; here waits of one length lowered the clock on most cores and not on all.

**F5 and F7 behind the low parts, +0.5: mis-sized and misplaced, and the step that failed on every core.** The collision of VectorE and GpSimd came at the second row's turning (0.62, on five cores) and at the second output product (1.08, on all), with longer rows beside them, about 2 us in all: on cores 0 and 7, which didn't fall, the stage is 8.3 us longer, and 3.7 + 2.8 - 0.3 leave 2.1. dve_order got 1.2 of it back behind the first output product. I had priced one meeting of the two engines from [rows 9] and not looked for the next ones, though the change puts four more instructions of 1.52 on GpSimd. In the mean, with -0.3 for existing idle time, 3.7 + 2.8 + 2 + 1.3 - 0.3 = 9.5 is near the 9.3 measured.

**The end, 0.** A fall in the sixth or seventh unit on seven cores instead of four, and 1.3 us behind the last unit, which no step had; both showed only in the trace of after, and why they came stays open.

**The method.** I followed one core, 0, and took it for the slowest after the change too. Its own span grew by 2.5 us, close to the forecast's 2.75, but by luck: its first fill came 5.9 us earlier and its stage up to the query product was 8.3 longer, two misses that cancel. It had the latest context before, and loads_before shows that the loads mostly end that spread, so most of the other cores gained less up to the first fill, and lost more up to the query product. Put alone into the kernel before, the parts give -2.7 (loads, up to the first fill), +3.5 (fills) and +3.0 (softmax, up to the query product); scores and start, put on top of the loads in early_fitted, gain 1.0 up to the query product and lose 2.6 behind the last unit.

## What to carry to other kernels

A stage in which one engine is busy throughout, and the others only just keep up, has no room for a step that adds work to two engines that hinder each other: price each new instruction on VectorE and GpSimd against everything that lies beside it on the other. Filler work is not a cost that can simply be moved away: taking it out of an order made with it let waits grow and brought new collisions (keys_back). A wait of some microseconds on TensorE is paid with its own length, and on many cores with 1.7 us of clock; which cores, its length didn't tell here. And a forecast for the slowest of eight cores can't be made by following the one that is slowest before.

## What was not expected

- A small write's end. The write of the second batch row's gates to memory (SP's queue: start, us, issue) and the loads behind it, core 6 of after, then core 0 of loads_again:

```profile
203.09 0.32 SPq L507 DMA_DIRECT2D gate_scratch<-gateT  x1
207.41 0.98 SPq L512 DMA_DIRECT2D gateB<-gate_scratch  x2
```

```profile
193.16 0.33 SPq L512 DMA_DIRECT2D gate_scratch<-gateT  x1
194.51 0.98 SPq L517 DMA_DIRECT2D gateB<-gate_scratch  x2
```

  From issue to issue it is 1.34 to 1.70 us on every core of the kernel before, loads_before, loads_again, fills_before, softmax_before and input_two. In the changed kernel it is 1.4 on three cores and 3.0 to 4.3 on the other five, and all runs with its start are split so, early_fitted with eight of eight at 2.4 to 3.4; on core 6 of after the DMA engines are busy for 0.04 of that time. VectorE stands idle ahead of the row that needs it on five cores of after, 0.3 to 1.8 us, 0.6 in the mean of eight (0.1 before), so it makes at most half of the 1.3 us behind the last unit; core 1, with 3.4 us for the write, has hardly more there (71.8) than the kernel before. The cause stays open; the number of input loads is not it.
- A fall that the end of the span didn't cut off always took 1.7 us or 3.4, at whatever place, and filling one gap hardly lowered the count of falls (on eight cores, without those at the end, 21 in after and 20 in stall_warm).
